# Both attentions of a transformer block taken by pairs of units instead of one unit a step

### What does this kernel compute?

```python
n = layer_norm(x, ln1_g, ln1_b)
x = x + attention(n, n, a1_wq, a1_wk, a1_wv, a1_wo, a1_bo)
n = layer_norm(x, ln2_g, ln2_b)
x = x + attention(n, context, a2_wq, a2_wk, a2_wv, a2_wo, a2_bo)
x = geglu_ff(layer_norm(x, ln3_g, ln3_b), ff_w1, ff_b1, ff_w2, ff_b2) + x
# then one more cross-attention with 20 heads of 8, in two key segments (77 and 51 keys)

def attention(x, ctx, wq, wk, wv, wo, bo):        # 20 heads of 64
    q, k, v = heads(x @ wq), heads(ctx @ wk), heads(ctx @ wv)
    attn = softmax(einsum('bhid,bhjd->bhij', q, k) * 64 ** -0.5)
    return merge(einsum('bhij,bhjd->bhid', attn, v)) @ wo + bo
```

### What was edited?

The loop over 14 steps becomes a loop over pairs of units (p = 0, 2, 4, 6, 8). The scores of the pair are made one after the other, unit p in pA and pB, unit p+1 in pS0 and pS1. Then the two units before are weighed, one into pT_ and one into pO, and projected. Queries and keys of a unit go into the same banks as its scores, once its predecessor there has been exponentiated, and stand side by side on TensorE. pT_ and pO take the turned probabilities (one head each), the outputs, and the values of the first attention and the last chunk of values of both. Of the turned probabilities VectorE copies head 0 and ScalarE head 1 (before, in the first attention, ScalarE copied nearly all); odd units are copied into vz, whose clearing on GpSimd moves behind both attentions. The number of products, transposes and copies is as before. VectorE takes its casts two at a time, twice a pair of units; the last two calls stand behind the last output copy of the first attention. In the second attention the first four units have an order of their own.

```diff
-LAG_T, LAG_O = 3, 4
-STEPS = PAIRS + LAG_O
 UNITS = 2 * PAIRS
-CTX_AT = 3
+DUOS = PAIRS // 2
 K_AHEAD = 2
-V_LATE = {(0, 1): (0, 0), (0, 2): (0, 1), (0, 4): (1, 0), (0, 5): (1, 1), (0, 7): (2, 0), (0, 8): (2, 1), (1, 8): (2, 0), (1, 9): (2, 1)}
-FILL_AT = STEPS - 2
-
-KV_AT = {PAIRS + 2: 0, PAIRS + 3: 1}
+
+
+V_LATE = {(0, 1): (1, 0), (0, 2): (1, 1), (0, 3): (2, 0), (0, 4): (2, 1), (1, 2): (2, 0), (1, 3): (2, 1)}
+
+KV_AHEAD = 2
...
-T_BY_DVE = {(0, 1, 0)} | {(1, p, 0) for p in range(PAIRS)}
-POOL_SKIPS = ((0, 6),)
-SPLIT_LATER = (2, 8)
+POOL_SKIPS = ((0, 6), (1, 0))
...
+        duo = [(pA, pB), (pS0, pS1)]
+        pX = [pT_, pO]
+        pT_of = [[pT[:, hh, :] for hh in range(2)], [vz[:, hh * T:(hh + 1) * T] for hh in range(2)]]
+        oT_of = [oT[:, :]] * (PAIRS - 1) + [prob[:, 0, 0, :]]
...
-                    if (a, p) == (1, 7):
-                        pool.wait_ge(cT_full, KC)
-                        pool.memset(vz[:, :], 0.0).then_inc(vx_zero, 1)
...
+            pool.wait_ge(o_full, UNITS)
+            pool.memset(vz[:, :], 0.0).then_inc(vx_zero, 1)
...
+            def query(a, p):
+
                 u = a * PAIRS + p
-                pe.wait_ge(norm_done, 2 * u + hh + 1)
-                if u + hh > 0:
-                    pe.wait_ge(t_done, 2 * u + hh)
-                for b in range(B):
-                    last = nc.tensor.transpose(pT_[:, b * N:(b + 1) * N], prob[:, u % 2, hh, b * N:(b + 1) * N], ident[:, :])
-                last.then_inc(t_full, 1)
+                bank = duo[p % 2][0]
+                if (a, p) == (1, 2):
+                    bank = pX[0]
+                elif (a, p) == (1, 3):
+                    bank = pA
+                    pe.wait_ge(e_done, 2 * PAIRS + 1)
+                elif a == 1 and p < 2:
+                    pe.wait_ge(ahead_done, len(AHEAD) - 1 + p)
+                else:
+                    pe.wait_ge(e_done, 2 * (u - 2) + 1)
+                cols = slice(p * P, (p + 1) * P)
+                weights_ready(f"q{a + 1}", cols)
+                product(bank[:, :], terms(f"q{a + 1}", cols, slice(0, T), False),
+                        1 if (a, p) == (1, 0) else None).then_inc(qa_full, 1)
+
+            def keys(a, p):
+
+                u = a * PAIRS + p
+                bank = duo[p % 2][1]
+                if (a, p) == (1, 2):
+                    bank = pX[1]
+                elif (a, p) == (1, 3):
+                    bank = pB
+                    pe.wait_ge(e_done, 2 * PAIRS + 2)
+                else:
+                    pe.wait_ge(e_done, 2 * (u - 2) + 2)
+                cols = slice(p * P, (p + 1) * P)
+                weights_ready(f"k{a + 1}", cols)
+                product(bank[:, :], terms(f"k{a + 1}", cols, slice(0, T), False), None).then_inc(ka_full, 1)
...
                     for hh in range(2):
                         r = slice(DH * hh, DH * hh + DH)
-                        last = mm(pS[hh][:, t], qT[r, p % 2, t], kT[r, p % 2, t], True, True)
+                        last = mm(duo[p % 2][hh][:, t], qT[r, p % 2, t], kT[r, p % 2, t], True, True)
...
+            def p_transposes(a, p):
+
+                u = a * PAIRS + p
+                for hh in range(2):
+                    pe.wait_ge(norm_done, 2 * u + hh + 1)
+                    if p % 2:
+                        pe.wait_ge(turned[hh], u)
+                    elif (a, p) == (0, 0):
+                        pe.wait_ge(v_done, B - 1 + hh)
+                    elif (a, p) == (1, 0):
+                        pe.wait_ge((qa_done, ka_done)[hh], PAIRS + 3)
+                    elif (a, p // 2) in V_LATE:
+                        c, j = V_LATE[a, p // 2]
+                        pe.wait_ge(v_done, V_AT[a, c, 2 * j + hh] + 1)
+                    else:
+                        pe.wait_ge(o_done, u - 1 + hh)
+                    for b in range(B):
+                        last = nc.tensor.transpose(pX[hh][:, b * N:(b + 1) * N], prob[:, u % 2, hh, b * N:(b + 1) * N], ident[:, :])
+                    last.then_inc(t_full, 1)
...
-                for s in range(STEPS):
-                    if a == 0 and s == CTX_AT:
-                        pe.wait_ge(ctx_in, 16)
-                        for kc in range(KC):
-                            for b in range(B):
-                                last = nc.tensor.transpose(pY[kc][:, b * N:(b + 1) * N], ctx_raw[:, b, kc * P:(kc + 1) * P],
-                                                           ident[:, :])
-                            last.then_inc(cT_full, 1)
-                    if s < PAIRS and (a, s) not in FIRST:
-                        into_a(A_AT["q", a, s], f"q{a + 1}", slice(s * P, (s + 1) * P), norm=1 if (a, s) == (1, 0) else None)
-                    if LAG_T <= s < PAIRS + LAG_T:
-                        p_transposes(a, s - LAG_T, 0)
-                    if s < PAIRS and (a, s) not in FIRST and (a == 0 or s >= K_AHEAD):
-                        keys(a, s)
-                    if a == 0 and PAIRS <= s < PAIRS + K_AHEAD:
-                        keys(1, s - PAIRS)
-                    if a == 1 and s in KV_AT:
-                        keys_values(KV_AT[s], 1)
-                    if s >= LAG_O:
-                        project(a, s - LAG_O)
-                    if LAG_T <= s < PAIRS + LAG_T:
-                        p_transposes(a, s - LAG_T, 1)
-                    if (a, s) == (0, FILL_AT):
-                        values_a(1, 0, 0)
-                    if 1 <= s <= PAIRS:
-                        scores(a, s - 1)
-                    if a == 1 and s + 1 in KV_AT:
-                        keys_values(KV_AT[s + 1], 0)
-                    if (a, s) in V_LATE:
-                        values_a(a, *V_LATE[a, s])
-                        values_b(a, *V_LATE[a, s])
-                    if LAG_T <= s < PAIRS + LAG_T:
-                        weigh(a, s - LAG_T)
-                    if (a, s) == (0, FILL_AT):
-                        values_b(1, 0, 0)
-
+                        values_ahead(i)
+                    for p in range(2):
+                        query(1, p)
+                for p in range(0, PAIRS, 2):
+                    if (a, p) != (1, 2):
+                        for i in range(2):
+                            scores(a, p + i)
+                    if (a, p) == (1, 0):
+                        for i in range(2, 4):
+                            query(1, i)
+                            keys(1, i)
+                        p_transposes(1, 0)
+                        for i in range(2, 4):
+                            scores(1, i)
+                        p_transposes(1, 1)
+                        continue
+                    if (a, p) == (0, 0):
+                        for b in range(B):
+                            late_values(0, 0, b)
+                        context_transposes()
+                    if p >= 2:
+                        for i in range(2):
+                            weigh(a, p - 2 + i)
+                        project(a, p - 2)
+                    if p + 2 < PAIRS:
+                        query(a, p + 2)
+                        keys(a, p + 2)
+                    elif a == 0:
+                        keys(1, 0)
+                    else:
+                        keys_values(0, 0)
+                    if (a, p // 2) in V_LATE:
+                        c, j = V_LATE[a, p // 2]
+                        for i in range(2):
+                            late_values(a, c, 2 * j + i)
+                    if p >= 2:
+                        project(a, p - 1)
+                    p_transposes(a, p)
+                    if p + 3 < PAIRS:
+                        query(a, p + 3)
+                        keys(a, p + 3)
+                    elif a == 0:
+                        keys(1, 1)
+                    else:
+                        keys_values(0, 1)
+                    p_transposes(a, p + 1)
+                if a == 0:
+                    values_ahead(0)
+                else:
+                    keys_values(1, 0)
+                for i in range(2):
+                    weigh(a, PAIRS - 2 + i)
+                if a == 0:
+                    values_ahead(1)
+                else:
+                    keys_values(1, 1)
+                for i in range(2):
+                    project(a, PAIRS - 2 + i)
...
+            to_split = iter(range(FIRST_SPLIT, len(CHUNKS)))
+
+            def split_chunks():
+                for i in itertools.islice(to_split, CHUNKS_A_STEP):
                     high(i)
                     if i in DVE_LOWS:
                         low(i)
...
+                    if p >= 2:
+                        o_copy(a, p - 2)
+                    for hh in range(2):
+                        if (a, p) != (1, 2):
+                            maximum(a, p + 1, hh)
+                        inverse(a, p, hh)
+                    if p >= 2:
+                        o_copy(a, p - 1)
+                    if (a, p) == (0, 0):
+                        for b in range(B):
+                            v_copy(0, 0, b)
```

(234 more changed lines are left out.)

125 lines of the change are left out of this document (27 added, 98 removed).

### What did one profiled run look like?

One profiled execution on the slowest core, in us unless ns is written; L12 is line 12 of the kernel. 1 busy time (PEld: TensorE's weight loads), 2 busy tenths in 40 slices (PEclk: granted clock), 3 DMA queues, 4 the chain that ended last, 5 costly groups with the idle time before them and its releaser, 6 DMA issues.

```text
span 250.7 us, 5456 instructions; the slowest of 8 cores (247.9 to 250.7 us)
## 1 busy us (share of the span) xinstructions
PE 231.2 (92%) x1990; PEld 189.6 (76%) x1990; DVE 148.6 (59%) x308; ACT 141.3 (56%) x478; POOL 130.8 (52%) x146
## 2 busy tenths in 40 slices
PE   4887899999999989987999999999999998899993
PEld 2655677888888778865888888887879886678882
DVE  2962697557658965625554455454184238988913
ACT  2673766547666632557666655354345436797750
POOL 0590776657638883107833663433343999942210
PEclk9999999999999999999999999999999999999999
DMA  5689727873301202200010000000010000000000
GB/s 115 179 189 263 237 61 162 279 191 97 92 4 40 54 0 42 79 1 0 4 39 0 3 0 3 1 3 0 3 18 0 3 0 0 0 3 3 17 16 26
DMA packets 11003, 13.94 MB, mean 56 GB/s; under 512 B 993, under 2 KB 7778, under 8 KB 10978
## 3 DMA queue, kind: packets, MB, share of 16 engines
q1 hardware_dynamic: 10832, 13.53, 20.6%
q10 hardware_dynamic: 146, 0.07, 0.2%
HBM read 13.27 MB, written 0.33 MB: 54 GB/s over the span
## 4 chain that ended last, share of the span: by engine, by line
PE 70%; DVE 12%; ACT 6%; DMA 5%; issue 3%; POOL 3%; SPq 0%; DVEq 0%; POOLq 0%
PE pAB L715 29%; PE pY L715 11%; PE pO L715 10%; PE pS L715 9%; PE pT_ L793 6%; DMA staging<-in_k_rest 4%; ACT prob L556 3%; DVE nmx L1192 2%; DMA xc<-in_x 2%; PE pT_ L1014 2%; PE pY L1014 1%; DVE oT L1212 1%; DVE kT L1182 1%; DVE prob L1314 1%; DVE q_rest L1121 1%
## 5 line engine op out<-in xcount | busy, mean ns | idle before, releaser
L405 POOL TENSOR_TENSOR prob<-prob,rden 128x512 f32<-128x512 f32 x40 | 40.8, 1040 | 66.5 <-DVE rden L1201 66.3
L556 ACT ACTIVATE prob<-pS,nmx 128x128 f32<-128x128 f32 x160 | 56.2, 377 | 27.6 <-DVE nmx L1192 27.6
L1192 DVE TENSOR_REDUCE nmx<-pS 128x4 f32<-128x512 f32 x40 | 25.7, 685 | 30.6 <-PE pS L715 30.6
L547 ACT ACTIVATE pT<-pT_ 128x512 f32<-128x512 f32 x29 | 17.6, 608 | 30.9 <-PE pT_ L793 30.8
L556 ACT ACTIVATION_READ_ACCUMULATOR prob<-pS,nmx 128x1 f32 x160 | 34.7, 217 | 0.0
L793 PE MATMUL pT_<-ident,prob 128*128 128x128 f32 x160 | 24.5, 275 | 2.4 <-ACT pT L547 1.6
L715 PE MATMUL pS<-kT,qT 64*128 64x128 f32 x320 | 23.2, 284 | 1.8 <-ACT prob L556 1.3
L793 PEld LDWEIGHTS pT_<-ident,prob 128*128 128x128 f32 x160 | 19.1, 141 | 6.7 <-issue 4.1
L715 PEld LDWEIGHTS pS<-kT,qT 64*128 64x128 f32 x320 | 19.5, 187 | 6.2 <-issue 5.5
L715 PE MATMUL pO<-pT,V 128*64 128x128 f32 x320 | 21.9, 279 | 0.7 <-ACT pT L547 0.7
L1182 DVE COPY kT<-pAB 128x512 f32<-128x512 f32 x19 | 13.1, 688 | 13.6 <-PE pAB L715 13.6
(11 more groups left out here) (254 smaller groups left out, 547.6 us busy)
## 6 DMA issues: line engine op xcount, KB each, us to landing
staging<-in_k SPq DMA_DIRECT2D x5, 320.0 KB, 4.2
staging<-in_v SPq DMA_DIRECT2D x4, 320.0 KB, 9.3
staging<-in_q SPq DMA_DIRECT2D x3, 320.0 KB, 3.0
strA<-in_wo SPq DMA_DIRECT2D x1, 800.0 KB, 11.2
strB<-in_wo SPq DMA_DIRECT2D x1, 800.0 KB, 9.7
staging<-in_q_rest SPq DMA_DIRECT2D x3, 240.0 KB, 5.6
row<-in_rows SPq DMA_DIRECT2D x1, 640.0 KB, 12.0
staging<-in_w SPq DMA_DIRECT2D x2, 320.0 KB, 2.9
```

What stands on the lines that cost most here:

```text
L405: pool.tensor_tensor(v, v, rden[:, u % 2, hh, :].unsqueeze(2).broadcast_to([P, B, N]), ALU.mult).then_inc(norm_done, 1)
L547: nc.scalar.activation(pT[:, hh, :], pT_[:, :], ACT.Copy).then_inc(t_done, 1)
L556: last = nc.scalar.activation(prob[:, u % 2, hh, b * N:(b + 1) * N], pS[hh][:, b * N:(b + 1) * N], ACT.Exp, bias=nmx[:, u % 2, hh, b:b + 1 ...
L1192: nc.vector.tensor_reduce(nmx[:, u % 2, hh, :], pS[hh][:, :].rearrange("p (b n) -> p b n", b=B), AX.X, ALU.max, negate=True).then_inc(m_do ...
```

### How fast was the old version?

| | us |
|---|---|
| time, median of 3 runs | 252.78 (252.50 to 252.94) |
| the profiled execution's own time | 252.71 |
| its span, slowest core (the others from 247.9) | 250.7 |
| TensorE products busy | 231.2 (92%) |
| VectorE busy | 148.6 (59%) |
| ScalarE busy | 141.3 (56%) |
| GpSimd busy | 130.8 (52%) |

### Did it help?

Slower: a run takes 2.4% more time than it did.

| | before | after |
|---|---|---|
| time, median | 252.72 us (252.50 to 252.94) | 259.13 us |
| ratio | | 1.0245 (1.0215 to 1.0274) |
| profiled execution, slowest span | 252.71 and 250.7 us | 259.09 and 257.1 us |

The kernel became 6.4 us slower.

A forecast was written before the change was run, and what follows sets the result against it. TensorE was taken as the limit (busy 162.55 of 170 us); 252.8 - 1.8 (switches) - 3 (gaps) + 2 (given back) = 250.0, with 250.1 us expected, between 246.6 and 253.9.

The forecast's parts named there:

- everything TensorE needs should be ready a few microseconds early: In the steady part of a pair of units, TensorE's inputs are ready early because a unit's scores have two own banks.
- Given back: VectorE: VectorE's transposed copies in the first attention, in order with its casts: 1 us charged for key, value and transposed copies coming late.
- strongest way to the other side: Long casts put VectorE behind TensorE, about 1 us in each first-attention pair, norm chain 3 us late: 256.0 us.
- Given back: the norm chain: Four casts between the last output copy and the residual that starts the second norm: 1 us charged.
- Switches: On TensorE's stream, one entry into float32r products per unit instead of two; some 18 entries go, 1.8 us won.
- Gaps: TensorE's idle waits over both attentions, at most 7.5 us; the ramps lose part of theirs, 3 us expected gone.
- GpSimd's clearing of the value blocks: Moved behind both attentions, it should fall into idle time; no cost in the sum.

### Why was the prediction wrong?

**The main cause.** The kernel took 259.13 us instead of 252.72 because GpSimd's queue no longer fitted the new order. In the first attention it alternates between dividing a unit's probabilities and making low parts (what a weight chunk loses when it is cast) of chunks that VectorE has cast; behind one unit it pauses and makes no low part. The change regrouped TensorE, ScalarE and VectorE by pairs of units and left GpSimd's loop by units. VectorE's casts thereby came later than GpSimd asked for them, some of them behind a copy that waits for TensorE's transposes, and the divisions stood behind those low parts. TensorE waited 9.6 us for divisions where it had waited 0.3 us. Moving this pause from unit 6 to unit 2, and nothing else, brought 248.21 us and left 3.7 us of these waits; moving it to unit 8 brought 266.81 us and 13.5 us of them; dividing both units of a pair before any low part, with the pause at unit 2, brought 244.78 us and left none. With GpSimd as it was, and two of VectorE's casts a pair put ahead of the copy that waits for TensorE, one execution took 256.6 us: by this figure that copy was the smaller part of the cause.

**The step that failed.** The prediction said that in the steady part of a pair everything TensorE needs should be ready a few microseconds early, and gave as the reason that a unit's scores have two banks of their own. The banks were not what TensorE waited for. GpSimd's division was, and it stood in no term of the sum. GpSimd was idle for nearly half the span, but idle inside its queue, in front of a low part: unit 4's first reciprocal was ready at 55.2 us and its division ran at 60.4. In place of a gain of waits, TensorE's waits for divisions rose by 9.3 us (from 0.3 to 9.6). The diff leaves GpSimd's loop over the units of the first attention alone, and I did not ask what it has in its queue between two divisions.

**The clock.** It was in no term of the sum. After the waits, stretches of TensorE's stream ran at or near the lower of its two levels, 1.2 instead of 2.4 GHz: from 69 to 71 us the granted clock was 0.56, and one unit's scores took 2.08 instead of 1.16 us. The cores differ in it. Two of the eight kept a clock of 1.000 with 10.4 us of the same waits; from the scores of unit 2 to the first query product of the second attention they took 82.4 us, the slowest core 85.85 (117.39 - 31.54). So the lower clock cost the slowest core some 3.4 us. It is not the whole loss: the spans of the two cores at full clock were 252.9 and 253.1 us, where the same cores had 249.6 and 248.7 us in the kernel before. The Trainium skill, in "TensorE: Matmul & The Clock Gate", section "Part 1: The HAM clock gate", holds that "the default state is throttled, and activity releases the throttle". This case's trace agrees on six of the eight cores: on the slowest the clock was 1.00 from 20 to 40 us, and 0.56 from 69 to 71 us, behind a wait of 2.6 us. The other two kept 1.00 behind the same wait.

**Given back: VectorE.** The prediction charged 1 us for copies that come late behind casts and named, as its strongest way to the other side, about 1 us a pair. The engine was the right one, but the direction was the wrong one: what cost most was not casts that delayed copies, but casts that came too late for GpSimd, in part behind a copy that waited for TensorE. VectorE was busy 9.65 of 20 us where TensorE idled most. Up to the second attention TensorE waited 2.7 us for VectorE's copies, where it had waited 1.7 us before, so the charge of 1 us was of the right size; with both units of a pair divided before any low part these waits were 4.5 us, nearly all that was left there. That the strongest way gave 256.0 us, nearer to 259.13 than the forecast, does not make it the cause.

**Given back: the norm chain.** The charge of 1 us for four casts ahead of the residual did not come. The casts took 0.48 us each and ended 1.5 us before TensorE's output projection was there.

**Switches.** I forecast 1.8 us over both attentions from entering float32r products once a unit instead of twice. The sign fits, and the stream won more than that. Two units of the second attention took 13.2 us before (from 132.37 to 145.59); a pair took 14.09 us after, 1.41 of them for values that the old stretch did not have, so 12.7. The key products, behind a query's after and behind a transpose before:

```profile
148.93 0.63 PE L722 MATMUL pAB<-c_all,k_hi 128*128 128x512 f32 x2
...
149.62 0.63 PE L722 MATMUL pAB<-c_all,k_hi 128*128 128x512 f32 x2
```
```profile
135.87 0.72 PE L715 MATMUL pAB<-c_all,k_hi 128*128 128x512 f32 x2
...
136.66 0.63 PE L715 MATMUL pAB<-c_all,k_hi 128*128 128x512 f32 x2
```

From the first row to the second it is 0.69 us after and 0.79 before: this one entry cost 0.1 us, as the prediction had it. The second attention as a whole won 4.7 us, of which 1.5 are waits (3.0 before, 1.5 after); some 3 us are left for the denser stream, 0.3 us a unit, so 0.2 us a unit lie elsewhere than in this entry. No run took one kind of switch away by itself, so how these 3 us divide stays open.

**Gaps.** Of 7.5 us of gaps I expected 3 gone. In the second attention 1.5 us went; in the first the waits grew. With both units of a pair divided before any low part, the second attention began at 101.94 us, where it began at 106.34 in the kernel before.

**GpSimd's clearing of the value blocks**, moved behind both attentions, cost nothing: from the last output projection of the second attention to the end of the span it was 70.5 us before and 70.6 after.

### What carries over to other kernels?

When the work is regrouped on some engines, write down the queue of every engine that shares a semaphore with them, the untouched ones first, and check for each urgent instruction what stands ahead of it and when that is released; the idle share of an engine says nothing about it. Put urgent work (here a division on the path to TensorE) ahead of background work (here low parts) in an in-order queue, and keep the producer of background work at least one group ahead of its consumer. Where the old order has an irregularity, such as a pause, look at what it protects: this one, moved by a few units, was worth from -10.9 to +7.7 us.

### What did the runs show of the hardware that was not expected?

The same wait of TensorE (2.6 us ahead of unit 5's transposes) was followed by a granted clock of 0.56 for 2 us on one core and left it at 1.00 on another core of the same execution. With the waits for divisions gone (244.78 us) every core was at 0.993 or above; with more of them (266.81 us) every core was at 0.980 or below. In this kernel, which TensorE bounds, waits thus cost more than their length: 9.6 us of them came with some 3.4 us of slower stream on the slowest core.

Removing waits also brought work of two engines together. VectorE's two casts of unit 4, in the kernel after and in the one that divides both units first:

```profile
62.80 0.88 DVE L1212 CAST k_hi<-staging 128x640 fp32r<-128x640 f32 x2
```
```profile
56.66 3.39 DVE L1214 CAST k_hi<-staging 128x640 fp32r<-128x640 f32 x2
```

The same two casts took 0.88 us with GpSimd idle for most of them and 3.39 us while GpSimd made four low parts (56.39 to 62.96), and TensorE then waited 0.5 us for the key copy behind them. The Trainium skill, in "SBUF — State Buffer", section "Who interferes with whom", says that VectorE's two-port operations and GpSimd share a pair of ports by an exclusive lock that one side holds for a whole instruction. The two rows agree with it in direction, 0.44 us a cast against 1.7 us; no run here changed the casts' form to test it.
